# Attention of a transformer block: four runs instead of three, six fixed batches of values and sums, the context's product on GpSimd

## The chip, the cores and the metric

One Trainium2 chip; the program runs on all 8 cores, which exchange nothing. The metric is the device time of the slowest core, in microseconds (us).

## The reference, cut to what matters

```python
xn = layernorm(x)                                   # x: 2 x 2048 x 1024
q, k, v = xn @ Wq.T, xn @ Wk.T, xn @ Wv.T           # 32 query heads of 32, 8 key/value heads of 32
q, k = rope(q), rope(k)
scores = q . k / sqrt(32)                           # 4 query heads share one key/value head
scores = where(causal, scores, min)
attn = softmax(scores)
s = (attn @ v) @ Wo.T
g = silu((xn @ (qw * sw).T) + bias)
out = x + s * g
```

Everything is in fp32. Large products are computed from pairs of fp16 numbers (a high part and a rest), so each needs three matrix products.

## The kernel before

Four cores share one of the two batch elements. A core owns 32 of every 128 tokens: 512 queries (R). There are three phases, each a block with one instruction stream for each engine, in which semaphores order the work: the first phase (layer norm, projections, gate), `attention`, and `last_phase` (output projection, gate, residual).

`attention` goes through 8 key/value groups (HKV), each with 16 key tiles (NT) of 128 keys. Keys lie on the partitions; the columns are the own queries of the 4 heads of the group. Tile kt concerns only queries at or behind it, so it has 4 x (512 - 32 kt) columns: 2048 for tile 0, 1920 for tile 1, down to 128 for tile 15. The tiles of a group lie one behind the other in a stream of 17408 columns, which is cut into 34 banks (N_X) of 512 columns. The fp32 buffer `prob` holds one group's stream; the next group writes over it bank by bank.

For each bank, TensorE computes scores into one of three PSUM banks `p_sc` (L1091, with a causal product L1094), and ScalarE takes the exponential into `prob` (L1038). Beside it TensorE computes the score maxima of a group about 1.25 groups ahead (L855, L859), and VectorE reduces them (L868). The values' product of a tile (L1116, 4 heads, fp32, into `p_val`) is the context; the values of a tile are let out in batches: `values_at` gives the bank count at which a tile's goes out, three banks behind the tile's last one and rounded up to a whole batch of 4.

The softmax sums are columns' sums over the keys. GpSimd first adds tiles to each other within a run (L975; runs start at tiles 0, 5 and 10: RUN_FIRST), in place over the run's first tile, and TensorE then sums the run's first tile over the partitions with a product with ones (L1105, into `p_sum`). A run's addition of its second tile waits until the values of the run's first tile are done, since it overwrites that tile. `sums_at` gives the bank count at which a run's sum product goes out; where sums and values share a place, sums go first. The last group's additions are VectorE's.

At a group's end ScalarE copies `p_val` to `cx32` (L1023) and `p_sum` to `rsum` (L1017). SyncE sends the sums through DRAM so that VectorE can invert them spread over 128 partitions (L1057), and back, over all rows of `rsum`. VectorE multiplies `cx32` by `rsum` (L1062, `end_group`), ScalarE copies the product to fp16 (L1027, `high`), and GpSimd subtracts for the rest (L1002, `rest`). These steps of group g are put, by INVERT_BEHIND and END_BEHIND, into the engines' streams in the middle of group g+1. Each engine's stream is strictly in order: an instruction that waits holds up all behind it.

Lines that set the order: ScalarE's exponential of a bank waits for the previous group's values and sums that still need that place in `prob`; scores of bank n wait for exponential n - 3.

```python
            for n in range(N_BANKS):
                exponentials(n)
                for g in range(HKV - 1):
                    ...
                    if n == group_sums_at(g) + END_BEHIND + 1:
                        high(g)
```

## Time and profile before

| | us |
|---|---|
| time, median of 3 runs (602.4 to 605.62) | 604.42 |
| the profiled execution's own time | 601.05 |
| its span on the slowest core, core 4 | 599.3 |
| spans of the cores | 589.4 to 599.3 |
| busy: TensorE / VectorE / ScalarE / GpSimd | 499.5 / 443.2 / 304.6 / 344.9 |

The profile is of one execution, on its slowest core. Times in it are counted from the span's start; attention's exponentials run from 277.3 to 545.4. PE is TensorE, DVE VectorE, ACT ScalarE, POOL GpSimd, SP SyncE. PEclk is TensorE's granted clock as a share of 2.4 GHz, which is a mean over the stretch of the levels it was granted. Busy TensorE time includes waiting inside a pipeline, so shares over 80% need not mean that no time is free. A timeline merges instructions of the same kind that follow closely; "x4" is then four of them, the length is from the first's start to the last's end, and the shape is the first's.

### The profile page before, as it was taken

The page shows a single profiled execution, that of the slowest core. Times are in us where ns is not written, and L with a number is a line of the kernel's source. Part 1 is how long each engine was busy: PE and PEld are TensorE (multiplying, and loading weights), DVE is VectorE, ACT ScalarE, POOL GpSimd, SP SyncE. Part 2 cuts the span into 40 slices and gives each one's busy share as a digit, 9 for nine tenths or more (in the row PEclk, how much of TensorE's full clock was granted, in tenths as well). Part 3 has the DMA queues.
Part 4 walks back from the last instruction along what each step waited for, and adds up shares of the span by engine and source line. Part 5 has one row for each costly group of instructions (what it writes and reads, how often), then busy time and mean ns, then how long its engine had stood idle before and what let it go on. Part 6 is the DMA issues. An engine that isn't in the chain of part 4 may idle for free. (4 is left out here: it accounts for less than half of the span.)

```text
span 599.3 us, 9223 instructions; the slowest of 8 cores (589.4 to 599.3 us)
## 1 busy us (share of the span) xinstructions
PE 499.5 (83%) x3509; PEld 239.4 (40%) x3509; DVE 443.2 (74%) x726; ACT 304.6 (51%) x440; POOL 344.9 (58%) x164
## 2 busy tenths in 40 slices
PE   0669994889589996598989898899988898596997
PEld 0545764465234442243344433334343343223443
DVE  5899999999758998377687878587876877067042
ACT  2546472386057010854657675576666676564300
POOL 1225731258041824882998999799998999901000
PEclk9979999788768886686899998898989898888999
DMA  8990149868876146520000000000000000000321
GB/s 247 308 328 35 60 128 287 283 205 209 254 206 191 43 133 157 157 81 1 1 2 19 3 3 20 1 21 2 21 2 3 19 2 20 2 20 15 126 89 53
DMA packets 26148, 56.22 MB, mean 94 GB/s; under 512 B 6108, under 2 KB 12380, under 8 KB 25848
## 3 DMA queue, kind: packets, MB, share of 16 engines
q1 hardware_dynamic: 26104, 55.63, 30.9%
q8 instruction: 28, 0.46, 0.3%
q14 instruction: 16, 0.13, 0.1%
HBM read 49.14 MB, written 6.41 MB: 93 GB/s over the span
## 5 line engine op out<-in xcount | busy, mean ns | idle before, releaser
L975 POOL TENSOR_TENSOR prob<-prob 128x1920 f32<-128x1920 f32 (+12 forms) x91 | 213.8, 2350 | 27.8 <-PE p_val L1116 15.9
L1038 ACT ACTIVATE prob<-p_sc,exp_scale 128x512 f32<-128x512 f32 x272 | 167.2, 689 | 76.7 <-PE p_sc L1094 43.6
L868 DVE TENSOR_REDUCE mpart<-p_max 128x1 f32<-128x512 f32 (+2 forms) x270 | 148.2, 605 | 54.1 <-PE p_max L855 38.8
L1091 PE MATMUL p_sc<-qs,ks 98*128 98x512 f16 (+3 forms) x368 | 109.3, 342 | 6.3 <-ACT prob L1038 4.3
L855 PE MATMUL p_max<-ks,qs 96*128 96x512 f16 (+2 forms) x270 | 96.7, 366 | 14.6 <-DVE mpart L868 14.5
L1116 PE MATMUL p_val<-prob,vs 128*32 128x512 f32 (+15 forms) x1024 | 79.6, 429 | 0.0
L1091 PEld LDWEIGHTS p_sc<-qs,ks 98*128 98x128 f16 x368 | 34.5, 101 | 73.7 <-ACT prob L1038 39.7
L759 PE MATMUL acc<-wg,qs 128*128 128x256 f16 x384 | 49.1, 296 | 8.6 <-ACT qs L632 4.6
L759 PE MATMUL acc<-xown,w_out 128*128 128x512 f16 x192 | 52.3, 446 | 0.0
L759 PE MATMUL acc<-qs,wg 128*128 128x512 f16 x192 | 48.4, 409 | 0.0
L829 PE MATMUL acc<-wg,xown 128*128 128x512 f16 x128 | 42.5, 460 | 6.3 <-ACT z L730 6.3
L759 PEld LDWEIGHTS acc<-wg,qs 128*128 128x128 f16 x384 | 40.5, 106 | 16.3 <-issue 4.7
L375 POOL TENSOR_TENSOR xh<-z,xh 128x1024 f16<-128x1024 f32 x8 | 17.5, 2201 | 51.1 <-ACT xh L623 51.1
L1183 PE MATMUL out_acc<-w_out,qs 128*128 128x512 f16 x192 | 44.3, 396 | 1.0 <-PEq L905 1.0
L855 PEld LDWEIGHTS p_max<-ks,qs 96*128 96x128 f16 x270 | 27.3, 101 | 37.1 <-DVE mpart L868 23.6
L1116 PEld LDWEIGHTS p_val<-prob,vs 128*32 128x32 f32 x1024 | 27.0, 114 | 33.0 <-ACT prob L1038 15.5
L975 DVE TENSOR_TENSOR prob<-prob 128x1920 f32<-128x1920 f32 (+12 forms) x13 | 16.6, 1274 | 24.8 <-PE p_val L1116 24.0
L759 PEld LDWEIGHTS acc<-xown,w_out 128*128 128x128 f16 x192 | 21.3, 111 | 30.4 <-issue 30.4
L375 POOL TENSOR_TENSOR xh<-w_out,xh 128x1024 f16<-128x1024 f32 x8 | 17.5, 2189 | 27.4 <-ACT xh L623 27.4
L399 POOL TENSOR_TENSOR wg<-z,wg 128x1024 f16<-128x1024 f32 x8 | 17.9, 2247 | 25.5 <-ACT wg L671 25.5
L1105 PE MATMUL p_sum<-prob,ones 128*32 128x512 f32 (+2 forms) x192 | 19.5, 489 | 13.8 <-POOL prob L975 11.9
L1183 PEld LDWEIGHTS out_acc<-w_out,qs 128*128 128x128 f16 x192 | 19.3, 101 | 25.9 <-issue 5.0
(110 smaller groups left out, 696.6 us busy)
## 6 DMA issues: line engine op xcount, KB each, us to landing
wg<-in_wq SPq DMA_DIRECT2D x16, 512.0 KB, 10.3
z<-in_qw SPq DMA_DIRECT2D x16, 512.0 KB, 5.8
z<-in_x SPq DMA_DIRECT2D x8, 512.0 KB, 13.7
w_out<-in_x SPq DMA_DIRECT2D x8, 512.0 KB, 18.5
pairs<-pair SPq DMA_DIRECT2D x16, 256.0 KB, 2.4
w_out<-in_wo SPq DMA_DIRECT2D x8, 512.0 KB, 14.0
ks<-pairs SPq DMA_DIRECT2D x24, 128.0 KB, 3.6
cs<-in_tables SPq DMA_DIRECT2D x5, 512.0 KB, 5.5
```

Of the source, the lines that this page charges most:

```text
L375: nc.gpsimd.tensor_tensor(xh[:, n % 2, 1, :], xin(n // TT, n % TT), xh[:, n % 2, 0, :], ALU.subtract).then_inc(rest_done, 1)
L399: nc.gpsimd.tensor_tensor(wg[:, 1, k, :], raw, wg[:, 0, k, :], ALU.subtract).then_inc(gate_split, 1)
L759: last = nc.tensor.matmul(acc[group % ACC][:, 0:cols], lhsT, rhs, start=(n == 0), stop=(n == len(order) - 1))
L829: return nc.tensor.matmul(out, xown[:, a_, k, u // 2 * P:(u // 2 + 1) * P], wg[:, b_, k, u % 2 * TB:(u % 2 + 1) * TB], start=start, stop=stop)
L855: ins = nc.tensor.matmul(bank[:, 0:width], c["qs"][0:3 * DH, g, i, :, :].rearrange("p h q -> p (h q)"), c["ks"][0:3 * DH, g, block_ * TB:b ...
L868: nc.vector.reduce_max(into, bank[:, 0:width], AX.X).then_inc(c["max_taken"], 1)
L975: eng.tensor_tensor(total, total, prob[:, START[kt]:START[kt + 1]], ALU.add).then_inc(tile_added, 1)
L1038: nc.scalar.activation(prob[:, b * TB:(b + 1) * TB], p_sc[n % BANKS][:, :], ACT.Exp, scale=c["exp_scale"][:, 0:1]).then_inc(exp_done, 1)
L1091: ins = nc.tensor.matmul(out, ks[0:KS, g, kt * P:(kt + 1) * P], rows, start=True, stop=not diagonal)
L1105: ins = nc.tensor.matmul(p_sum[h * DH:(h + 1) * DH, k * OWN:R], c["ones"][:, :], by_heads(k)[:, :, h, :], start=(k == 0), stop=(k == RUN_F ...
L1116: ins = nc.tensor.matmul(p_val[h * DH:(h + 1) * DH, k * OWN:R], vs[:, k, g * DH:(g + 1) * DH], by_heads(k)[:, :, h, :], start=(k == 0), st ...
L1183: ins = nc.tensor.matmul(acc[n][:, :], cx[:, a_, g, t * P:(t + 1) * P], wo[:, b_, g, half * TB:(half + 1) * TB], start=(g == 0 and a_ + b_ ...
```

## The change

The runs start at tiles 0, 3, 7 and 11 (12 additions a group instead of 13). In the last group (ADDED_GROUPS = 7) nothing is added: TensorE takes the sum product of each of its 16 tiles by itself, and VectorE has no additions any more. Values and sums go out at six fixed places in a group of 34 banks: when 3, 9, 15, 20, 26 or 32 banks are scored. SUMS_BEHIND falls from 14 to 12. The context's product (`end_group`) moves from VectorE to GpSimd, after the addition of tile 6 of the next group; ScalarE's `high` and GpSimd's `rest` go two banks later than before. By the new rules a group's values go at bank 9 (tile 0), 15 (1, 2), 20 (3), 26 (4, 5, 6), 32 (7, 8, 9) and 37 (10 to 15), its sums at 26 (run 0), 37 (run 1) and 43 (runs 2 and 3), where 37 and 43 are banks 3 and 9 of the next group. Before, they alternated between even and odd groups: tile 0 at 8 or 10, the last run's sums at 44 or 46.

```diff
--- before.py
+++ after.py
@@ -64,16 +64,19 @@
 N_X = STREAM // TB
 BANKS = 3
 
-RUN_FIRST = (0, 5, 10)
-RUNS = len(RUN_FIRST)
-RUN_OF = [sum(f <= kt for f in RUN_FIRST) - 1 for kt in range(NT)]
-
-ADDITIONS = [max(kt, RUN_FIRST[RUN_OF[kt]] + 1) - RUN_OF[kt] for kt in range(NT)]
-
-
-BATCH = 4
+RUN_FIRST = (0, 3, 7, 11)
+ADDED_GROUPS = HKV - 1
+RUN_STEPS = [g * NT + kt for g in range(ADDED_GROUPS) for kt in RUN_FIRST] + list(range(ADDED_GROUPS * NT, HKV * NT))
+RUN_OF = [sum(first <= s for first in RUN_STEPS) - 1 for s in range(HKV * NT)]
+RUNS_UNTIL = [RUN_OF[g * NT + NT - 1] + 1 for g in range(HKV)]
+
+
+ADDITIONS = [max(s, RUN_STEPS[RUN_OF[s]] + 1) - RUN_OF[s] for s in range(ADDED_GROUPS * NT)]
+
+
+BATCH_AT = (3, 9, 15, 20, 26, 32)
 VALUES_BEHIND = 3
-SUMS_BEHIND = 14
+SUMS_BEHIND = 12
 LAST_SUMS_BEHIND = 8
 INVERT_BEHIND = 7
 END_BEHIND = 14
@@ -900,8 +903,6 @@
     KS = 3 * DH + 2
     STEPS = HKV * NT
     N_BANKS = HKV * N_X
-
-    POOL_STEPS = STEPS - NT
     with ExitStack() as stack:
         sb = lambda name, shape, dt: stack.enter_context(nc.sbuf_tensor(name, shape, dt))
         ps = lambda name, shape, dt: stack.enter_context(nc.psum_tensor(name, shape, dt))
@@ -936,17 +937,11 @@
 
             return prob[:, START[kt]:START[kt + 1]].rearrange("p (i h q) -> p i h q", h=G, q=OWN)
 
-        def run_of(s):
-            return s // NT * RUNS + RUN_OF[s % NT]
-
-        def additions(s):
-            return s // NT * (NT - RUNS) + ADDITIONS[s % NT]
-
         def last_tile(n):
-            return n // RUNS * NT + (RUN_FIRST + (NT,))[n % RUNS + 1] - 1
+            return (RUN_STEPS + [STEPS])[n + 1] - 1
 
         def whole_batches(banks):
-            return -(-banks // BATCH) * BATCH
+            return min(n for n in (banks // N_X * N_X + at for at in BATCH_AT + (N_X + BATCH_AT[0],)) if n >= banks)
 
         def values_at(s):
 
@@ -954,25 +949,13 @@
 
         def sums_at(n):
 
-            return whole_batches(banks_until(last_tile(n)) + (LAST_SUMS_BEHIND if n % RUNS == RUNS - 1 else SUMS_BEHIND))
+            if last_tile(n) >= ADDED_GROUPS * NT:
+                return max(values_at(last_tile(n)), ADDED_GROUPS * N_X + BATCH_AT[2])
+            return whole_batches(banks_until(last_tile(n)) + (LAST_SUMS_BEHIND if n + 1 in RUNS_UNTIL else SUMS_BEHIND))
 
         def group_sums_at(g):
-            return sums_at(g * RUNS + RUNS - 1)
-
-        def add(eng, s):
-
-            kt, first = s % NT, RUN_FIRST[RUN_OF[s % NT]]
-            k = kt - first
-            if k == 0:
-                return
-            total = prob[:, START[first] + k * P:START[first + 1]]
-            eng.wait_ge(exp_done, banks_until(s))
-            if k == 1:
-
-                eng.wait_ge(values_done, s)
-
-            wait(eng, tile_added, additions(s) - 1)
-            eng.tensor_tensor(total, total, prob[:, START[kt]:START[kt + 1]], ALU.add).then_inc(tile_added, 1)
+            return sums_at(RUNS_UNTIL[g] - 1)
+
 
         @block.sync
         def _(sp):
@@ -1001,18 +984,42 @@
                 pool.wait_ge(ctx_high, g + 1)
                 nc.gpsimd.tensor_tensor(cx[:, 1, g, :], cx32[:, :], cx[:, 0, g, :], ALU.subtract).then_inc(ctx_rest, 1)
 
-            rests = 0
+            def add(s):
+
+                kt, first = s % NT, RUN_STEPS[RUN_OF[s]] % NT
+                k = kt - first
+                if k == 0:
+                    return
+                total = prob[:, START[first] + k * P:START[first + 1]]
+                pool.wait_ge(exp_done, banks_until(s))
+                if k == 1:
+
+                    pool.wait_ge(values_done, s)
+
+                wait(pool, tile_added, ADDITIONS[s] - 1)
+                nc.gpsimd.tensor_tensor(total, total, prob[:, START[kt]:START[kt + 1]], ALU.add).then_inc(tile_added, 1)
+
+            def end_group(g):
+
+                pool.wait_ge(inverse_in, 16 * G * (g + 1))
+                pool.wait_ge(ctx_out, g + 1)
+                nc.gpsimd.tensor_tensor(cx32[:, :], cx32[:, :], rsum[:, :], ALU.mult).then_inc(ctx_done, 1)
+
+            ends, rests = 0, 0
             for s in range(STEPS):
-                if s < POOL_STEPS:
-                    add(nc.gpsimd, s)
-                if rests < HKV - 1 and banks_until(s) >= group_sums_at(rests) + END_BEHIND + 2:
+                if s < ADDED_GROUPS * NT:
+                    add(s)
+                if ends < HKV - 1 and banks_until(s) >= group_sums_at(ends) + END_BEHIND:
+                    end_group(ends)
+                    ends += 1
+                if rests < HKV - 1 and banks_until(s) >= group_sums_at(rests) + END_BEHIND + 4:
                     rest(rests)
                     rests += 1
 
         @block.scalar
         def _(act):
             def evacuate_sums(g):
-                act.wait_ge(sums_done, (g + 1) * RUNS)
+                act.wait_ge(sums_done, RUNS_UNTIL[g])
                 wait(act, ctx_done, g)
                 nc.scalar.activation(rsum[:, :], p_sum[:, :], ACT.Copy).then_inc(sums_evacuated, 1)
 
@@ -1034,7 +1041,7 @@
                 if held >= 0:
 
                     act.wait_ge(values_done, held + 1)
-                    act.wait_ge(sums_done, run_of(held) + 1)
+                    act.wait_ge(sums_done, RUN_OF[held] + 1)
                 nc.scalar.activation(prob[:, b * TB:(b + 1) * TB], p_sc[n % BANKS][:, :], ACT.Exp,
                                      scale=c["exp_scale"][:, 0:1]).then_inc(exp_done, 1)
 
@@ -1045,7 +1052,7 @@
                         evacuate_ctx(g)
                     if n == group_sums_at(g) + 1:
                         evacuate_sums(g)
-                    if n == group_sums_at(g) + END_BEHIND + 1:
+                    if n == group_sums_at(g) + END_BEHIND + 3:
                         high(g)
             evacuate_ctx(HKV - 1)
             evacuate_sums(HKV - 1)
@@ -1056,26 +1063,12 @@
                 dve.wait_ge(few_in, 16 * (g + 1))
                 nc.vector.reciprocal(few[:, :], few[:, :]).then_inc(few_inverted, 1)
 
-            def end_group(g):
-
-                dve.wait_ge(inverse_in, 16 * G * (g + 1))
-                nc.vector.tensor_tensor(cx32[:, :], cx32[:, :], rsum[:, :], ALU.mult).then_inc(ctx_done, 1)
-
-            added = POOL_STEPS
             for n in range(N_BANKS):
                 for m in pieces_between(n * TB, (n + 1) * TB):
                     take_maximum(nc, dve, c, p_max, m)
                 for g in range(HKV - 1):
                     if n == group_sums_at(g) + INVERT_BEHIND:
                         invert(g)
-                    if n == group_sums_at(g) + END_BEHIND:
-                        end_group(g)
-                while added < STEPS and banks_until(added) <= n:
-                    add(nc.vector, added)
-                    added += 1
-            while added < STEPS:
-                add(nc.vector, added)
-                added += 1
 
         @block.tensor
         def _(pe):
@@ -1096,14 +1089,17 @@
                     ins.then_inc(scored, 1)
 
             def sums(n):
-                g, k = n // RUNS, RUN_FIRST[n % RUNS]
+                g, k = RUN_STEPS[n] // NT, RUN_STEPS[n] % NT
                 if k == 0:
 
                     wait(pe, sums_evacuated, g)
-                pe.wait_ge(tile_added, additions(last_tile(n)))
+                if g < ADDED_GROUPS:
+                    pe.wait_ge(tile_added, ADDITIONS[last_tile(n)])
+                else:
+                    pe.wait_ge(exp_done, banks_until(last_tile(n)))
                 for h in range(G):
                     ins = nc.tensor.matmul(p_sum[h * DH:(h + 1) * DH, k * OWN:R], c["ones"][:, :], by_heads(k)[:, :, h, :],
-                                           start=(k == 0), stop=(k == RUN_FIRST[-1]))
+                                           start=(k == 0), stop=(n + 1 in RUNS_UNTIL))
                 ins.then_inc(sums_done, 1)
 
             def values(s):
@@ -1126,7 +1122,7 @@
                     scores(s, n, lo, hi)
                     for m in pieces_between(g * STREAM + lo, g * STREAM + hi):
                         score_maximum(nc, pe, c, p_max, m)
-                while summed < HKV * RUNS and sums_at(summed) <= n + 1:
+                while summed < len(RUN_STEPS) and sums_at(summed) <= n + 1:
                     sums(summed)
                     summed += 1
                 while valued < STEPS and values_at(valued) <= n + 1:
@@ -1134,7 +1130,7 @@
                     valued += 1
             for s in range(valued, STEPS):
                 values(s)
-            for n in range(summed, HKV * RUNS):
+            for n in range(summed, len(RUN_STEPS)):
                 sums(n)
 
 
```

## Rows read from the trace of the kernel before

**Rows 1.** Windows: length, busy PE, PEld, DVE, ACT, POOL; then PE's clock and DMA

```profile
319.30:352.80 33.50, 29.59 (x273) 13.16 (x275) 26.60 (x48) 22.38 (x37) 31.70 (x15) 1.00 0.04 10
352.80:388.80 36.00, 31.74 (x272) 12.95 (x265) 25.05 (x44) 22.03 (x37) 31.59 (x14) 0.91 0.03 9
...
422.30:457.20 34.90, 30.47 (x273) 12.65 (x269) 25.12 (x45) 22.03 (x37) 31.66 (x15) 0.95 0.04 10
...
490.70:526.60 35.90, 27.53 (x239) 10.28 (x235) 12.96 (x23) 21.92 (x37) 31.61 (x14) 0.85 0.04 9
```

**Rows 2.** GpSimd's instructions by shape: busy us, mean ns, idle before

```profile
L975 POOL TENSOR_TENSOR prob<-prob 128x1664 f32<-128x1664 f32 x7 | 26.0, 3712 | 1.0
L975 POOL TENSOR_TENSOR prob<-prob 128x1536 f32<-128x1536 f32 x7 | 25.6, 3657 | 1.0
L975 POOL TENSOR_TENSOR prob<-prob 128x1280 f32<-128x1280 f32 x7 | 20.2, 2891 | 1.2 <-POOL prob L975 1.2
L975 POOL TENSOR_TENSOR prob<-prob 128x1152 f32<-128x1152 f32 x7 | 18.4, 2626 | 1.0
...
L975 POOL TENSOR_TENSOR prob<-prob 128x640 f32<-128x640 f32 x7 | 10.8, 1538 | 1.2 <-POOL prob L975 1.0 <-PE p_val L1116 0.2
L975 POOL TENSOR_TENSOR prob<-prob 128x512 f32<-128x512 f32 x7 | 8.9, 1269 | 1.0
...
L1002 POOL TENSOR_TENSOR qs<-cx,qs 128x512 f16<-128x512 f32 x6 | 6.9, 1157 | 0.0
```

**Rows 3.** Timeline of GpSimd: start, length, what, idle time before it

```profile
352.75 16.08 POOL L975 TENSOR_TENSOR prob<-prob 128x1920 f32<-128x1920 f32 x4 [0.17 <-POOL prob L975]
...
388.81 4.25 POOL L975 TENSOR_TENSOR prob<-prob 128x1920 f32<-128x1920 f32 x1 [2.80 <-PE p_val L1116]
```

**Rows 4.** Timeline of ScalarE in groups 1, 2 and 3

```profile
332.65 1.25 ACT L1038 ACTIVATE prob<-p_sc,exp_scale 128x512 f32<-128x512 f32 x2
...
365.58 0.63 ACT L1027 ACTIVATE qs<-cx 128x512 f16<-128x512 f32 x1 [2.80 <-DVE cx L1062]
366.11 2.40 ACT L1038 ACTIVATE prob<-p_sc,exp_scale 128x512 f32<-128x512 f32 x4
...
390.38 0.60 ACT L1017 ACTIVATE rsum<-p_sum 128x512 f32<-128x512 f32 x1
...
401.64 0.63 ACT L1027 ACTIVATE qs<-cx 128x512 f16<-128x512 f32 x1 [0.24 <-DVE cx L1062]
```

**Rows 5.** Timeline of VectorE: the context's product (L1062), the last group's additions (L975)

```profile
362.34 3.20 DVE L1062 TENSOR_TENSOR cx<-cx,rsum 128x512 f32<-128x512 f32 x1
...
526.69 6.29 DVE L975 TENSOR_TENSOR prob<-prob 128x1920 f32<-128x1920 f32 x3 [19.45 <-PE p_val L1116]
...
539.11 0.68 DVE L1062 TENSOR_TENSOR cx<-cx,rsum 128x512 f32<-128x512 f32 x1
```

**Rows 6.** Timeline of TensorE: sum products (L1105) and value products (L1116)

```profile
337.01 1.12 PE L1116 MATMUL p_val<-prob,vs 128*32 128x288 f32 x16
...
340.30 1.07 PE L1105 MATMUL p_sum<-prob,ones 128*32 128x512 f32 x8
341.18 0.89 PE L1116 MATMUL p_val<-prob,vs 128*32 128x224 f32 x16
...
386.07 0.87 PE L1105 MATMUL p_sum<-prob,ones 128*32 128x192 f32 x8 [2.16 <-POOL prob L975]
...
523.99 0.87 PE L1105 MATMUL p_sum<-prob,ones 128*32 128x192 f32 x8 [4.84 <-POOL prob L975]
```

**Rows 7.** Timeline of ScalarE in the last group, and the chain that ended last

```profile
539.82 0.63 ACT L1027 ACTIVATE qs<-cx 128x512 f16<-128x512 f32 x1 [1.75 <-DVE cx L1062]
...
546.89 0.60 ACT L1023 ACTIVATE cx<-p_val 128x512 f32<-128x512 f32 x1 [1.52 <-PE p_val L1116]
549.96 0.60 ACT L1017 ACTIVATE rsum<-p_sum 128x512 f32<-128x512 f32 x1 [2.47 <-PE p_sum L1105]
...
550.86 44.35 PE out_acc L1183 x192
```

## The prediction

> **What bounds the kernel now.** I read the page first: four engines are busy for half to four fifths of the span and the chain that ended last holds only the output projection, which begins when the last group's sums are finished [rows 7]. So the question is what paces attention up to there. I cut it into windows at GpSimd's first addition of each key/value group (for group 7, whose additions VectorE makes, at VectorE's first) [rows 1]. GpSimd is busy 31.6 to 31.7 us in every window; windows are 33.5 us where it waits for nothing and 34.9 to 36.0 where it does. TensorE is busy 29.6 us in a window whose clock was granted in full. GpSimd's own timeline [rows 3] shows a seamless string: four additions in 16.08 us with 0.13 us between them, and at the border one hole, 2.80 us before group 3's first addition, waiting for TensorE's value product of tile 0. That product stands behind the sum product in TensorE's order, and the sum product waited 2.16 us for GpSimd's last addition [rows 6]. Where tile 0's product goes out a batch ahead of the sums (groups 2, 4, 6: bank 8 against 10) the hole is missing. So GpSimd is the pace: 13 additions, one subtraction, and at every other border a handover of 1.4 us (34.9 less 33.5), 2.8 us where TensorE's clock had fallen to 1.2 GHz while it idled (clock 0.91 and 0.85 in those windows) [rows 1, 6].
>
> **The change, part by part.** I count from the end of tile 0's value product of a group (time 0), when GpSimd may start that group.
>
> *Four runs instead of three.* Additions of tiles 3, 7 and 11 fall away, those of 5 and 10 come in. Gone: 3.71 + 2.63 + 1.54 = 7.88 us [rows 2]. New, of widths 1408 and 768: 128 columns cost 0.27 us ((3.71 - 2.63) / 4), so 2.89 + 0.27 = 3.16 and 1.54 + 0.27 = 1.81. GpSimd: -2.9 us a group. TensorE gets 1376 columns of sums instead of 1056, and 512 columns take 0.88 us (340.30 to 341.18, 1.72 ns each [rows 6]), so +0.55 us a group, in a window where it has 3.9 us free: nothing, unless that slack is gone.
>
> *The product on GpSimd.* +1.27 us a group, taken from the addition of the same width (512); the bounds are the subtraction's 1.16 and the next wider addition's 1.54. VectorE loses an operation that took it 3.20 us when it met an addition and 0.68 alone [rows 5]. While it ran, tile 4's addition took longer: 3.66 us where the slope from its neighbours gives 3.42. I credit 0.26 us.
>
> VectorE's product started at 362.34 and ended at 365.54 [rows 5], half a microsecond after tile 3's addition (the string from 352.75, 16.08 us less tile 4's 3.66 and a gap: 365.0 [rows 2, 3]). The Trainium skill ("SBUF — State Buffer", section "SBUF: two separate sides") says that VectorE with two SBUF inputs and GpSimd take one port pair by an exclusive lock, so that the loser blocks for the whole instruction. For VectorE the trace agrees. By that rule GpSimd would get back all of VectorE's 0.68 us, not 0.26, and six groups would be 2.5 us shorter than my sum.
>
> *So without any new wait* GpSimd's string is 33.5 - 7.88 + 4.97 + 1.27 - 0.26 = 31.6 us.
>
> *Six fixed batches.* Banks 9, 15, 20, 26, 32 and 37 (3 of the next group) carry values; both late sums of a group go at bank 43, which is bank 9 of the next group, ahead of its tile 0. So now every border has the handover that only every other one had: 1.4 us (the sum of 160 columns instead of 192 is 0.06 less; at half clock 2.8). That is a loss.
>
> *A new wait in ScalarE's queue.* This decides. ScalarE's copy of the finished context (`high`) stands after exponential 60, that is after bank 26 of the next group, and waits for the product. GpSimd reaches that product only after tile 6's addition. Its time: 16.08 less tile 3 (3.84) less 0.26 = 12.0 to the end of tile 4, then 0.13 + 3.16 + 0.13 + 2.89 = 18.3, then 0.13 + 1.27 = 19.7. ScalarE's time: in group 1 the exponential of bank 26 began at 332.65 [rows 4], 13.3 after 319.3. The new order adds one bank (0.57, from four exponentials in 2.40 [rows 4]) and the first run's sum (0.9), and drops the copy and its wait before it (1.1): 13.7, ended by 14.4. So ScalarE stands still from 14.4 to 19.7 with banks 27 on queued behind the copy. TensorE has three score banks: it fills 27 to 29 and stops at 30. The inverses are no cover or cause: the sums' evacuation at 390.38 had its product ready by 401.6 [rows 4], 11 us later, and here it would be at about 13, before 18.3.
>
> Who waits for that: GpSimd's next addition is tile 8, first of its run, and it waits for the value product of tile 7, which now goes at bank 32, after scores 30 and 31. Score 31 needs exponential 28. Copy from 19.75, exponential 27 from 20.3 (0.53 after the copy's start), 28 from 20.85 to 21.55, score 31 and its maxima to 22.0, tile 7's values 0.6 (tiles 7 and 8 took 1.12 [rows 6]) to 22.6. GpSimd wanted to start at 19.8: it idles 2.9 us. Before, VectorE's product cost ScalarE as much (2.80 us idle [rows 4]), but the values that GpSimd needed next had gone out ahead of it. The next run's values (tile 11) go at bank 37: 22.6 + 0.9 for tiles 8 and 9, five banks at 0.57, 0.7 for a sum, 0.9 for values come to 28, and GpSimd asks at 30.5: covered. Tile 3's product, at bank 20, is done about when GpSimd asks for it (8.5). A fallen clock after ScalarE's stop would add up to 0.5.
>
> The period: 31.6 + 2.9 + 1.4 = 35.9 us. From group 1 to group 7 there are six, and the last border will have the fallen clock as now (4.84 us of idling before 523.99 [rows 6]), +1.0: 216.4 us against 526.6 - 319.3 = 207.3 [rows 1, 5]: +9.1.
>
> *Group 0* has no product. Net one bank less up to the next group's start: -0.6.
>
> *Last group.* VectorE's additions go, and with them the tail: sums ended 3.1 us after the values (546.89 to 549.96 [rows 7]); now the sums of tiles 10 to 15 (672 columns) follow, 1.2: -1.9. ScalarE's 1.75 us wait for VectorE's product [rows 7] goes, as GpSimd has nothing queued there: -1.75. In the loop TensorE gets 3680 columns of sums, 6.3 us, less the 0.9 of the run it had: +5.4. Sum +1.8; bounds -1 (they hide in waits for ScalarE) and +3.5 (part at half clock).
>
> *Output projection*: 44.35 us [rows 7], unchanged.
>
> Sum: +9.1 - 0.6 + 1.8 = +10.3 us on the profiled execution's 601.05 (span 599.3), which is 3.4 below the median of the runs. On the median: 604.42 + 10.3 = 614.7.
>
> **Rivals.** *The stop doesn't reach GpSimd* (faster). The 2.9 us fall out of six periods: 6 x 33.0 + 1.0 = 199.0, which is -8.3; with -0.6 and +1.8 it makes -7.1, so 597.3. For it: the additions saved are certain and TensorE has slack. Against: it would need tile 7's values before 19.8, and bank 32 is behind ScalarE's stop. It decides from a stall of 2.9 - 10.3 / 6 = 1.2 us down. *Partly paid*: a stall of 1 to 1.5 us, about 604. *The clock falls at each border* (slower still): with TensorE idle twice a group, handover 2.8 and tile 7's values 0.5 later, up to +9 more: 623. For it: clocks 0.91 and 0.85 in the windows where TensorE waited; against: after the stop I leave it under 2 us of idling at the border.
>
> **Chances.** Forecast 0.72, the clock 0.08, partly paid 0.07, the stop hidden 0.13. The forecast's own range, from the last group's bounds, the product's and the clock's half microsecond: 608 to 621. Leaving out most of the hidden case, the range is 602 to 622. Under 0.5% (3 us) nothing can be told from no change: faster 0.14, same 0.07, slower 0.79.
>
> **What the new profile would show.** GpSimd: twelve additions a group, a product of 1.2 to 1.3 us between tiles 6 and 8, and two holes, near 2.9 us before tile 8 and 1.4 before tile 1, both released by the value product; a period near 36 us. ScalarE: about 5 us idle ahead of the copy, released by GpSimd's product. TensorE: its longest idle time behind exponentials in mid-group, under 2 us at the sums. Last group: sums for each tile, no VectorE additions. The forecast is wrong if ScalarE arrives at the copy less than 2 us before the product, if GpSimd starts tile 8 without a hole, or if the tile-wise sums cost more than 4 us.

## The result, and the profile after

The changed kernel took 637.48 us, median of 4 runs (631.64 to 646.09), against 605.02 for the kernel before (602.4 to 607.95): a ratio of 1.051 (95% interval 1.037 to 1.065), 5% slower. The forecast was 614.7 with 602 to 622 as its range. In some executions the cores of one die show a lower granted clock and take longer, as cores 2 and 3 do in the profiled one, so what follows is read from core 4, on the other die, and every ratio leaves such executions out, while the medians have all of them in.

The spans and granted clocks of all cores (a few of the lines):

```profile
core 2: 629.9 us, clock 0.837
...
core 4: 615.0 us, clock 0.908
...
die 0 (median of its cores): 627.5 us, clock 0.857
die 1 (median of its cores): 618.1 us, clock 0.895
```

The windows between GpSimd's first additions, as in [rows 1]; the last is from tile 0's values of group 7 to the output projection:

```profile
312.30:350.50 38.20, 31.85 (x279) 14.48 (x278) 26.35 (x45) 22.28 (x37) 29.72 (x14) 0.91 0.04 9
350.50:388.80 38.30, 31.61 (x280) 14.41 (x279) 26.35 (x45) 22.27 (x37) 29.75 (x15) 0.91 0.04 9
...
426.90:464.70 37.80, 30.89 (x279) 14.12 (x278) 26.35 (x45) 22.27 (x37) 29.69 (x15) 0.91 0.03 9
...
503.90:541.30 37.40, 28.82 (x247) 11.73 (x246) 15.44 (x24) 21.95 (x37) 29.69 (x14) 0.84 0.04 9
541.30:569.30 28.00, 24.07 (x301) 10.58 (x298) 0.25 (x1) 17.22 (x29) 2.42 (x2) 0.97 0.04 11
```

GpSimd's work per group fell, from 31.7 to 29.7 us, and the period rose: it was between 33.5 and 36.0 us in [rows 1], and it is between 37.4 and 39.2 now. From group 1 to group 7 it is 541.3 - 312.3 = 229.0 us against 207.3: +21.7. The last group takes 28.0 us instead of 24.2: +3.8.

GpSimd by shape (busy us, mean ns, idle time before and what ended it), against [rows 2]:

```profile
L1000 POOL TENSOR_TENSOR prob<-prob 128x1536 f32<-128x1536 f32 x7 | 24.1, 3440 | 2.2 <-ACT prob L1045 1.1 <-POOL prob L1000 1.0
L1000 POOL TENSOR_TENSOR prob<-prob 128x1408 f32<-128x1408 f32 x7 | 22.2, 3174 | 1.0
...
L1000 POOL TENSOR_TENSOR prob<-prob 128x1024 f32<-128x1024 f32 x7 | 16.5, 2351 | 32.2 <-PE p_val L1112 31.4 <-ACT prob L1045 0.8
...
L1000 POOL TENSOR_TENSOR prob<-prob 128x768 f32<-128x768 f32 x7 | 12.6, 1806 | 1.0
...
L1006 POOL TENSOR_TENSOR cx<-cx,rsum 128x512 f32<-128x512 f32 x6 | 7.6, 1261 | 0.0
```

The 1024 columns are tile 8, the first addition of its run. Ahead of it GpSimd idles 32.2 us in all, 31.4 of it released by TensorE's value product: 5.2 to 5.6 us in each of groups 1 to 5, 3.87 in group 6. GpSimd's timeline of one group, against [rows 3]:

```profile
320.88 9.78 POOL L1000 TENSOR_TENSOR prob<-prob 128x1536 f32<-128x1536 f32 x3 [0.17 <-POOL prob L1000]
330.62 1.26 POOL L1006 TENSOR_TENSOR cx<-cx,rsum 128x512 f32<-128x512 f32 x1
337.48 2.35 POOL L1000 TENSOR_TENSOR prob<-prob 128x1024 f32<-128x1024 f32 x1 [5.60 <-PE p_val L1112]
...
350.54 4.26 POOL L1000 TENSOR_TENSOR prob<-prob 128x1920 f32<-128x1920 f32 x1 [1.56 <-PE p_val L1112]
```

Both forecast holes are there: 1.56 us at the border, and 5.60 before tile 8, where 2.9 was forecast. What happens in that hole is in the timelines of the three other engines. ScalarE, against [rows 4] (L1045 is the exponential, L1034 the copy):

```profile
326.66 0.69 ACT L1045 ACTIVATE prob<-p_sc,exp_scale 128x512 f32<-128x512 f32 x1 [2.11 <-PE p_sc L1084]
331.91 0.63 ACT L1034 ACTIVATE qs<-cx 128x512 f16<-128x512 f32 x1 [4.57 <-POOL cx L1006]
332.45 0.67 ACT L1045 ACTIVATE prob<-p_sc,exp_scale 128x512 f32<-128x512 f32 x1
333.35 2.08 ACT L1045 ACTIVATE prob<-p_sc,exp_scale 128x512 f32<-128x512 f32 x3 [0.23 <-PE p_sc L1087]
```

VectorE, in place of [rows 5]: it makes the next group's shift from the score maxima, four small operations (L880 to L889, `make_shift`):

```profile
327.66 0.22 DVE L880 TENSOR_REDUCE full<-mpart 128x16 f32<-128x64 f32 x1
327.92 2.78 DVE L882 TENSOR_SCALAR mpair<-full 128x16 f16<-128x16 f32 x1
330.73 1.18 DVE L884 SCALAR_TENSOR_TENSOR mpair<-full,mpair 128x16 f16<-128x16 f32 x1
331.94 0.21 DVE L889 STREAM_TRANSPOSE mrows<-mpair 128x32 f16<-128x32 f16 x1
```

TensorE, against [rows 6], and the window in which its clock had fallen (the mean granted clock is the third number from the end):

```profile
327.68 0.34 PE L858 MATMUL p_max<-ks,qs 96*128 96x384 f16 x1 [0.22 <-DVE mpart L871]
...
332.39 0.61 PE L858 MATMUL p_max<-ks,qs 96*128 96x512 f16 x1 [4.14 <-DVE mpart L871]
...
336.13 1.19 PE L1112 MATMUL p_val<-prob,vs 128*32 128x288 f32 x8
```

```profile
331.40:338.20 6.80, 5.81 (x37) 3.05 (x41) 4.48 (x10) 3.85 (x6) 1.20 (x2) 0.50 0.01 1
```

ScalarE stands for 4.57 us as forecast, until 331.9. But what TensorE waits for last isn't ScalarE, as had been forecast: it stands 4.14 us for VectorE's maxima, and VectorE stands in two operations on 16 columns. The first ends at 330.70 as tile 6's addition does (330.66), the second at 331.91 as GpSimd's product does (331.88). Then all three start at once. The granted clock had fallen before TensorE's stop was over and stays at 0.50, which is 1.2 GHz, until 338.2, so that tile 7's values take 1.19 us and come at 337.3.

The last group and the chain's last long piece, against [rows 7]:

```profile
567.32 0.60 ACT L1030 ACTIVATE cx<-p_val 128x512 f32<-128x512 f32 x1 [0.76 <-PE p_val L1112]
568.41 0.60 ACT L1024 ACTIVATE rsum<-p_sum 128x512 f32<-128x512 f32 x1 [0.50 <-PE p_sum L1101]
```

```profile
569.32 41.61 PE out_acc L1179 x192
```

The sums end 1.1 us after the values (3.1 before), yet the group is 3.8 us longer.

Two groups of this kernel have one of the two stops alone. Group 0 has neither product nor copy. On six of the eight cores VectorE's shift met tile 6's addition there, and the hole before tile 8 is 4.0 to 5.8 us all the same. Core 7, also on the other die:

```profile
301.36 2.40 DVE L882 TENSOR_SCALAR mpair<-full 128x16 f16<-128x16 f32 x1
304.45 0.61 PE L858 MATMUL p_max<-ks,qs 96*128 96x512 f16 x1 [2.76 <-DVE mpart L871]
309.54 2.35 POOL L1000 TENSOR_TENSOR prob<-prob 128x1024 f32<-128x1024 f32 x1 [5.81 <-PE p_val L1112]
```

On cores 4 and 5 the same operation took 0.25 us in group 0, and GpSimd waited 0.8 us before tile 8, for ScalarE. In group 6 TensorE has no maxima left to make, and only ScalarE's copy stops it (the shift is late there too, but nothing waits behind it). Core 4:

```profile
524.72 0.61 PE L1084 MATMUL p_sc<-qs,ks 98*128 98x128 f16 x2 [5.38 <-ACT prob L1045]
527.30 2.35 POOL L1000 TENSOR_TENSOR prob<-prob 128x1024 f32<-128x1024 f32 x1 [3.87 <-PE p_val L1112]
```

### The profile page after: what moved, and what is told of

Its sections match the earlier page's. It is cut to its first block and busy times, and to the rows that moved or that the text cites. A ratio compares the mean times of both kernels' runs of the same rounds, so it can differ in the third digit from the quotient of the medians.

```text
span 629.9 us, 9510 instructions; the slowest of 8 cores (611.9 to 629.9 us)
## 1 busy us (share of the span) xinstructions
PE 520.8 (83%) x3669; PEld 252.8 (40%) x3669; DVE 422.3 (67%) x706; ACT 305.8 (49%) x440; POOL 331.8 (53%) x164
## 5 line engine op out<-in xcount | busy, mean ns | idle before, releaser
L1000 POOL TENSOR_TENSOR prob<-prob 128x1920 f32<-128x1920 f32 (+5 forms) x84 | 192.0, 2285 | 70.1 <-PE p_val L1112 61.6
L1045 ACT ACTIVATE prob<-p_sc,exp_scale 128x512 f32<-128x512 f32 x272 | 168.8, 693 | 107.8 <-PE p_sc L1084 73.4
L1084 PE MATMUL p_sc<-qs,ks 98*128 98x512 f16 (+3 forms) x368 | 120.5, 375 | 9.8 <-ACT prob L1045 7.3
L858 PE MATMUL p_max<-ks,qs 96*128 96x512 f16 (+2 forms) x270 | 105.9, 403 | 19.6 <-DVE mpart L871 19.2
L1112 PE MATMUL p_val<-prob,vs 128*32 128x512 f32 (+15 forms) x1024 | 81.9, 457 | 0.0
L1084 PEld LDWEIGHTS p_sc<-qs,ks 98*128 98x128 f16 x368 | 37.1, 108 | 75.1 <-issue 38.9
L762 PE MATMUL acc<-xown,w_out 128*128 128x512 f16 x192 | 49.1, 425 | 1.6 <-DVE xown L494 1.6
L1112 PEld LDWEIGHTS p_val<-prob,vs 128*32 128x32 f32 x1024 | 31.9, 124 | 38.2 <-issue 23.4
L762 PE MATMUL acc<-qs,wg 128*128 128x512 f16 x192 | 45.8, 393 | 0.0
L1101 PE MATMUL p_sum<-prob,ones 128*32 128x160 f32 (+15 forms) x352 | 34.8, 498 | 8.1 <-POOL prob L1000 8.1
L762 PEld LDWEIGHTS acc<-xown,w_out 128*128 128x128 f16 x192 | 20.4, 107 | 29.7 <-issue 20.1
L402 POOL TENSOR_TENSOR wg<-z,wg 128x1024 f16<-128x1024 f32 x8 | 17.9, 2248 | 25.7 <-ACT wg L674 25.7
L1087 PE MATMUL p_sc<-causal 128*128 128x128 bf16 x128 | 31.4, 247 | 0.0
```

The source lines that it names most:

```text
L762: last = nc.tensor.matmul(acc[group % ACC][:, 0:cols], lhsT, rhs, start=(n == 0), stop=(n == len(order) - 1))
L858: ins = nc.tensor.matmul(bank[:, 0:width], c["qs"][0:3 * DH, g, i, :, :].rearrange("p h q -> p (h q)"), c["ks"][0:3 * DH, g, block_ * TB:b ...
L1000: nc.gpsimd.tensor_tensor(total, total, prob[:, START[kt]:START[kt + 1]], ALU.add).then_inc(tile_added, 1)
L1045: nc.scalar.activation(prob[:, b * TB:(b + 1) * TB], p_sc[n % BANKS][:, :], ACT.Exp, scale=c["exp_scale"][:, 0:1]).then_inc(exp_done, 1)
L1084: ins = nc.tensor.matmul(out, ks[0:KS, g, kt * P:(kt + 1) * P], rows, start=True, stop=not diagonal)
L1087: ins = nc.tensor.matmul(out[:, 0:P], c["causal"][:, 1, :], c["causal"][:, 0, :], start=False, stop=True)
```

## The experiments

Twelve kernels ran, in four sets; each ratio is to the kernel before on the same chip. The first set of four asks whether ScalarE's stop is the loss, and takes parts of the change alone.

**Copy later.** In the changed kernel only:

```diff
-                    if n == group_sums_at(g) + END_BEHIND + 3:
+                    if n == group_sums_at(g) + END_BEHIND + 9:
                         high(g)
```

> The changed kernel with one number changed: ScalarE's fp16 copy of the context stands after exponential 66 (bank 32) instead of 60 (bank 26). If the loss is ScalarE's stop at that copy with TensorE's fallen clock behind it, GpSimd's hole before tile 8 (5.6 us later than its string would have it) goes, the half-speed stretch of 6.8 us in mid-group goes or halves, the period falls from 38.2 to about 33.2 us, and the time by 25 to 31 us, to 603 to 608. If instead TensorE is the bound by its extra sums and batches (rival), or the product on GpSimd itself costs the time, the period stays at 37 us or more and the time over 625.

Measured: 623.13 us, ratio 1.034 (1.025 to 1.042), against 1.051 for the whole change: 1.7% less, not 4 to 5%. And it didn't come from the place that was changed. On core 4 the periods are 38.3 to 40.1 us, where 33.2 was expected, the hole before tile 8 is 5.38 us, and from group 1's first addition to the output projection it is 258.1 us, against 257.0 in the changed kernel. What differs is group 0 above all, 31.3 us on all eight cores, up to 37.1 in the changed kernel. VectorE and ScalarE of core 4:

```profile
325.27 2.79 DVE L882 TENSOR_SCALAR mpair<-full 128x16 f16<-128x16 f32 x1
328.10 1.19 DVE L884 SCALAR_TENSOR_TENSOR mpair<-full,mpair 128x16 f16<-128x16 f32 x1
```

```profile
330.72 2.07 ACT L1045 ACTIVATE prob<-p_sc,exp_scale 128x512 f32<-128x512 f32 x3 [5.44 <-PE p_sc L1087]
```

ScalarE does not wait at the copy any more, but for scores, 5.44 us, as TensorE waits for VectorE. Taking away the forecast's cause alone brings nothing back in the groups.

**Product back on VectorE**, in the changed kernel, by the rule that placed it before (here bank 23 of the next group); GpSimd's `end_group` is taken out, which isn't shown:

```diff
+            def end_group(g):
+                dve.wait_ge(inverse_in, 16 * G * (g + 1))
+                dve.wait_ge(ctx_out, g + 1)
+                nc.vector.tensor_tensor(cx32[:, :], cx32[:, :], rsum[:, :], ALU.mult).then_inc(ctx_done, 1)
...
+                    if n == group_sums_at(g) + END_BEHIND:
+                        end_group(g)
```

> The changed kernel with the context's product back on VectorE (at bank 23 of the next group); four runs, six batches and tile-wise sums stay, and so does the place of ScalarE's copy (bank 26). If the stop is the cause, it falls to under 1 us, GpSimd's string is 30.3 us and the period 32 to 33: 596 to 602. If the batches or the sums cost the time (rival), it stays over 620.

Measured: 609.91, ratio 1.007 (1.003 to 1.011). Most of the loss goes with the product's move, but not all: 596 to 602 was expected, and no gain is left of the saved additions. On core 4 ScalarE waited only 1.6 us for the product in all groups together, and yet a hole of 5.6 to 5.8 us stands before tile 8 in three of groups 1 to 6. In group 2 the shift's second operation took 2.84 us; in groups 3 and 5 VectorE's product did, 3.26 and 3.32 us, with the maxima queued behind it.

**Only the product** on GpSimd, in the kernel before: GpSimd's `end_group` as in the change, VectorE's taken out, GpSimd's subtraction two banks later (not shown), and

```diff
-                    if n == group_sums_at(g) + END_BEHIND + 1:
+                    if n == group_sums_at(g) + END_BEHIND + 3:
                         high(g)
```

> The kernel before with only the product on GpSimd, and ScalarE's copy and GpSimd's subtraction two banks later, as in the change. ScalarE stops at the copy for 5 to 8 us in every group, but the value product that GpSimd asks for next (tile 10's, at bank 34 or 36) has 8 or 9 banks to come after the stop and is asked for at 29 us. Theory: string 34.8 us, plus 0 to 2 us of waiting, so the period grows by 1.3 to 3 us and the time to 612 to 625. Rival (the product is a cost only by its own 1.27 us): 610 to 613. Rival (it is the batches that make the loss): no change, 604.

Measured: 616.83, ratio 1.026 (1.020 to 1.032). On core 4 ScalarE waited 43.7 us for the product in six groups, up to 8.7 us in one, and the periods are 35.7 to 37.9 us.

**Only four runs**, in the kernel before:

```diff
-RUN_FIRST = (0, 5, 10)
+RUN_FIRST = (0, 3, 7, 11)
```

> The kernel before with runs from tiles 0, 3, 7, 11 and nothing else changed. Theory (GpSimd is the pace): its string falls by 2.9 us a group, the mean period from 34.4 to 31.6 to 32.5, the time by 10 to 18 us, to 587 to 594. Rival (TensorE has no slack, so fewer additions give nothing back): within 4 us of the kernel before.

Measured: 576.31, ratio 0.961 (0.956 to 0.966): 4% faster, more than expected. A stretch of the middle groups of this kernel (core 4), and one of the kernel before:

```profile
313.90:493.30 179.40, 169.19 (x1549) 73.87 (x1546) 137.24 (x250) 125.80 (x210) 161.47 (x72) 0.97 0.05 11
```

```profile
319.30:490.70 171.40, 154.09 (x1353) 65.93 (x1355) 129.50 (x232) 111.30 (x185) 158.34 (x71) 0.95 0.04 10
```

ScalarE did 210 instructions in 179.4 us, one in 0.854 us; before, 185 in 171.4, one in 0.926. TensorE is busy 94% instead of 90%, and its clock is 0.97. So the pace seems to have gone from GpSimd to TensorE, which the kernel with five runs below tests.

The second set of four takes the other parts alone, and tests the new theory: in mid-group TensorE has two waits of the same length, and either is enough. VectorE's shift is shut out by GpSimd's operations, and ScalarE's copy waits for GpSimd's product.

**Only the batches**, in the kernel before:

```diff
-BATCH = 4
+BATCH_AT = (3, 9, 15, 20, 26, 32)
-SUMS_BEHIND = 14
+SUMS_BEHIND = 12
...
-            return -(-banks // BATCH) * BATCH
+            return min(n for n in (banks // N_X * N_X + at for at in BATCH_AT + (N_X + BATCH_AT[0],)) if n >= banks)
```

> The kernel before with only the six fixed batches (and the sums 12 banks behind instead of 14). GpSimd's string stays 33.5 us and each border now has the handover of 1.4 us: period 34.9 against 34.4, and VectorE's shift at bank 27 may meet another GpSimd operation. Theory: plus 0.5 to 3 us a group, 603 to 620. Rival (fewer batches save TensorE time that counts): 594 to 599.

Measured: 608.79, ratio 1.019 (1.003 to 1.034). From group 1 to 7 core 4 took 217.2 us against 207.3, 1.65 us more a group. The shift's first operation took 0.96 us on average there, not longer than before, so these 1.65 us have another cause, and it stays open.

**Only the last group's sums**, made from the changed kernel with runs, batches, SUMS_BEHIND, the product and its places as before (the last group's sums start at bank 14 instead of 15; parts of the edit aren't shown):

```diff
-RUN_FIRST = (0, 3, 7, 11)
+RUN_FIRST = (0, 5, 10)
-BATCH_AT = (3, 9, 15, 20, 26, 32)
+BATCH = 4
...
```

> The kernel before with only the last group's sums tile by tile; VectorE adds nothing there. The last group took 24.2 us from tile 0's values to the output projection before and 28.0 after the whole change. If the tile-wise sums alone make that, the time grows by 3 to 4 us, to 603 to 605; if it is the batches there, by 0 to 1.5.

Measured: 606.26, ratio 1.013 (1.002 to 1.023). On core 4 the last group took 27.7 us (521.5 to 549.2) instead of 24.2: the sums alone make the loss there.

**Both stops taken away**, in the changed kernel: the copy after bank 32, and GpSimd waits with tile 6's addition for the shift.

```diff
                 pool.wait_ge(exp_done, banks_until(s))
+                if kt == 6:
+                    pool.wait_ge(c["shift_done"], s // NT + 2)
...
-                    if n == group_sums_at(g) + END_BEHIND + 3:
+                    if n == group_sums_at(g) + END_BEHIND + 9:
```

> The changed kernel with ScalarE's copy after bank 32 and with one wait added: GpSimd starts tile 6's addition only when VectorE has made the next group's shift. New theory: TensorE stops in mid-group for two waits of the same length, ScalarE's copy behind GpSimd's product, and score maxima behind VectorE's shift, which is shut out of the shared port by tile 6's addition (2.78 us for 16 columns) and then by the product (1.18). Taking away the copy's wait alone gave 12 us. With both away the exponential 28 follows 27 within 2.5 us instead of 6, the half-speed stretch in mid-group goes, the added wait costs GpSimd about 1 us, the period is 33.5 to 35 and the time 602 to 611. Rival (the added wait on the pacing engine only costs): over 622.

Measured: 606.23 against 602.52 for the kernel before on that chip, with no interval. It is the copy-later kernel with a wait added to the engine that sets the pace, and on core 4 it is faster by 17.6 us from group 1's first addition to the output projection (240.5 against 258.1). VectorE, GpSimd and one window:

```profile
326.83 0.17 DVE L882 TENSOR_SCALAR mpair<-full 128x16 f16<-128x16 f32 x1
327.05 0.18 DVE L884 SCALAR_TENSOR_TENSOR mpair<-full,mpair 128x16 f16<-128x16 f32 x1
```

```profile
327.60 2.89 POOL L1002 TENSOR_TENSOR prob<-prob 128x1280 f32<-128x1280 f32 x1 [1.05 <-DVE mrows L889]
330.45 1.27 POOL L1008 TENSOR_TENSOR cx<-cx,rsum 128x512 f32<-128x512 f32 x1
331.68 2.34 POOL L1002 TENSOR_TENSOR prob<-prob 128x1024 f32<-128x1024 f32 x1
```

```profile
382.10:417.10 35.00, 31.38 (x279) 13.92 (x278) 22.62 (x45) 22.14 (x37) 29.67 (x15) 0.94 0.04 10
```

The two operations take 0.17 and 0.18 us. GpSimd pays 1.05 us for it, and the hole before tile 8 is gone. What is left against the kernel before is 3.3 us in six periods (210.6 against 207.3) and 5.7 in the last group (29.9 against 24.2), so the two stops are not the whole loss.

**Only the shift's stop taken away**: the added wait without the later copy.

> The changed kernel with only the added wait for the shift. The shift is made at once (two operations under 0.7 us together), but ScalarE's copy still waits for the product, now 1.1 us later. If both stops end together in the changed kernel, removing this one alone gives next to nothing: the hole before tile 8 stays at 4 to 6 us, the time within 12 us of the changed kernel's, 620 to 635. If VectorE's shift was the whole cause, the hole goes and the time is under 611.

Measured: 629.34, ratio 1.046 (1.032 to 1.059), the same as the whole change within the intervals; from group 1's first addition to the output projection core 4 took 257.2 us against 257.0. This is the forecast's own cause by itself, so its price can be read: VectorE, TensorE, the clock after it, GpSimd:

```profile
323.51 0.17 DVE L882 TENSOR_SCALAR mpair<-full 128x16 f16<-128x16 f32 x1
323.72 0.17 DVE L884 SCALAR_TENSOR_TENSOR mpair<-full,mpair 128x16 f16<-128x16 f32 x1
```

```profile
329.66 0.61 PE L1086 MATMUL p_sc<-qs,ks 98*128 98x128 f16 x2 [4.30 <-ACT prob L1047]
...
331.80 2.78 PE L1114 MATMUL p_val<-prob,vs 128*32 128x288 f32 x22
```

```profile
328.00:334.80 6.80, 5.14 (x37) 2.48 (x38) 1.41 (x3) 3.63 (x6) 2.01 (x2) 0.52 0.00 0
```

```profile
327.11 1.26 POOL L1008 TENSOR_TENSOR cx<-cx,rsum 128x512 f32<-128x512 f32 x1
333.16 2.35 POOL L1002 TENSOR_TENSOR prob<-prob 128x1024 f32<-128x1024 f32 x1 [4.79 <-PE p_val L1114]
```

TensorE stands 4.30 us for ScalarE at score 30, and then runs at 1.2 GHz. The hole is 4.79 us, where 2.9 had been worked out at full clock: 1.9 more. From 329.66 to the end of tile 7's values at 333.0 TensorE worked 3.3 us at 1.2 GHz. At 2.4 GHz that would be half, so 1.7 of the 1.9 us are the clock by this estimate.

The last four move the product, and look for the fastest kernel.

**Product one tile earlier**, in the changed kernel (after tile 5's addition):

```diff
-                if ends < HKV - 1 and banks_until(s) >= group_sums_at(ends) + END_BEHIND:
+                if ends < HKV - 1 and banks_until(s) >= group_sums_at(ends) + END_BEHIND - 2:
```

> The changed kernel with GpSimd's product one tile earlier (after tile 5's addition). ScalarE's copy is free 3 us earlier, but the shift at bank 27 now meets the product first and then tile 6's addition. First theory (ScalarE's stop is the cause): the hole before tile 8 shrinks from 5.6 to under 2 us, the time to 610 or less. New theory (either of two stops is enough): VectorE's shift ends only when tile 6's addition does, at about 19.8 us, the hole stays at 4 us or more, the time at 620 to 637.

Measured: 626.46, ratio 1.035 (1.016 to 1.053), with 5.6 us idle before tile 8 as before. VectorE of core 4:

```profile
332.38 0.98 DVE L882 TENSOR_SCALAR mpair<-full 128x16 f16<-128x16 f32 x1
333.38 2.81 DVE L884 SCALAR_TENSOR_TENSOR mpair<-full,mpair 128x16 f16<-128x16 f32 x1
```

The order of the two lengths is turned round with the order of GpSimd's two operations: first a short one, the rest of the product, then a long one, tile 6's addition. ScalarE's copy had waited only 1.55 us, so the hole comes from the shift.

**Five runs**, in the kernel before:

```diff
-RUN_FIRST = (0, 5, 10)
+RUN_FIRST = (0, 3, 6, 9, 12)
```

> The kernel before with five runs (tiles 0, 3, 6, 9, 12). With four runs GpSimd is busy 192 of 218 us in the seven groups and TensorE 208: the pace has gone to TensorE. Theory: one addition less a group gives nothing and its 0.4 us of sums cost a little: within 1% of the four runs' 576. Rival (GpSimd's string is still the pace): 563 to 568.

Measured: 586.0, ratio 0.968 (0.958 to 0.978), against 0.961 with four: no further gain from one addition less.

**Four runs and the product**, in the kernel before: the edits of *only four runs* and *only the product* together.

> The kernel before with four runs and the product on GpSimd (copy and subtraction two banks later), batches of four and the last group as before. If the product on GpSimd costs by the stop of ScalarE's copy whatever the batches are, the time is 585 to 600 against 576 with four runs alone. If it hurts only with the six batches, it is within 3 us of 576.

Measured: 608.64, ratio 1.002 (0.996 to 1.008). The product's move undoes the whole 4% without any new batches; on core 2 ScalarE waited 29.9 us for it in six groups. 585 to 600 was expected, so it costs more than that.

**Four runs, copy later**, in the kernel before:

```diff
-RUN_FIRST = (0, 5, 10)
+RUN_FIRST = (0, 3, 7, 11)
...
-                if rests < HKV - 1 and banks_until(s) >= group_sums_at(rests) + END_BEHIND + 2:
+                if rests < HKV - 1 and banks_until(s) >= group_sums_at(rests) + END_BEHIND + 6:
...
-                    if n == group_sums_at(g) + END_BEHIND + 1:
+                    if n == group_sums_at(g) + END_BEHIND + 5:
```

> The kernel before with four runs, and ScalarE's copy and GpSimd's subtraction four banks later than before. In the four-run kernel VectorE's product still meets an addition of GpSimd (3.55 us against 0.7) and ScalarE stands 2.8 us at the copy behind it, six times. Theory: with the copy later that wait goes, but VectorE's maxima wait for the same addition, as with the two stops of the changed kernel: the ratio to the kernel before stays near the 0.961 of the four runs alone, 0.95 to 0.965. Rival (ScalarE's wait is what costs): 2.8 us in each of six groups, ratio 0.935 to 0.945.

Measured: 581.47, ratio 0.968 (0.962 to 0.973), just above the 0.95 to 0.965 expected. Taking away ScalarE's wait behind VectorE's product brings nothing. The rival is out; the four runs alone stay the fastest kernel, 4% ahead of the kernel before and 9% ahead of the changed one.

All ratios together. The last column is core 4's time from group 1's first addition to the output projection, in microseconds; it leaves out group 0 and all that lies outside the groups:

| kernel | ratio to the kernel before | core 4, groups 1 to 7 |
|---|---|---|
| the kernel before | 1 | 231.6 |
| the whole change | 1.051 | 257.0 |
| ... copy later | 1.034 | 258.1 |
| ... shift first | 1.046 | 257.2 |
| ... both (of the medians) | 606.23 / 602.52 = 1.006 | 240.5 |
| ... product one tile earlier | 1.035 | 251.2 |
| ... product back on VectorE | 1.007 | 239.6 |
| only four runs | 0.961 | 213.6 |
| only the product / the batches / the last sums | 1.026 / 1.019 / 1.013 | 244.1 / 242.8 / 233.8 |
| four runs and the product | 1.002 | 236.6 |
| five runs / four runs, copy later | 0.968 / 0.968 | 215.6 / 217.9 |

## Why the prediction was wrong

The direction and the place were right: slower, by a hole of GpSimd's before tile 8 in each group, released by the value product. The size was a third: +10.3 forecast, +32 on the medians.

*The bound now*: right. With four runs alone, less work on GpSimd shortened the whole by 4%.

*Additions saved*: right. 3.17 and 1.81 us for the new shapes (forecast 3.16 and 1.81), and tile 4's 3.44 instead of 3.66 (forecast: 0.26 less). By the exclusive lock of the Trainium skill ("SBUF — State Buffer", section "SBUF: two separate sides") I had worked out 0.68 back for GpSimd. The trace shows 0.22. But in the kernel before VectorE's product ended at 365.54 and the addition beside it had started at 365.14, so no more than 0.40 us could be blocked: my 0.68 was misread, and the rule isn't decided on this side.

*Product's length*: 1.26 us (forecast 1.27). *Handover*: 1.56 us at the borders (forecast 1.4).

*ScalarE's stop*: right in time. Product ended 19.55 us after the group's start (forecast 19.7), the copy began at once, the next exponential at 20.1 (forecast 20.3).

*The stall of 2.9 us*: this is the step that failed, twice. First, the fallen clock after the stop was bounded at 0.5 us. TensorE stood over 4 us in each group and then ran at 1.2 GHz through the scores and values that GpSimd waited for. The kernel with ScalarE's stop alone shows the hole at 4.79 us, 1.9 more than forecast, of which the clock is some 1.7; group 6 of the changed kernel, with no maxima to make, shows 3.87. Second, I looked only at who waits for GpSimd's results, and not at who waits for its port. The shift's two operations on 16 columns took 2.78 and 1.18 us instead of 0.17 each, and TensorE waited for the maxima queued behind them. The trace of before held the warning. The same operation there (VectorE from 291 to 500 us)

```profile
L879 DVE TENSOR_SCALAR mpair<-full 128x16 f16<-128x16 f32 x6 | 9.4, 1559 | 0.2
```

took 1.56 us on average for 16 columns. I had quoted the port's rule for VectorE's product and not applied it to the rest of VectorE's stream; for those two operations it holds to 0.05 us. With both together the hole is 5.6 us: 2.9, the 1.9, and 0.8 more, as the maxima of banks 28 to 31 had still to be made. Each stop alone costs as much as both (258.1 and 257.2 us against 257.0 from group 1 on), and without either 16.5 us go (240.5). Why the shift meets tile 6's addition near its start in every group is argued, not shown: the fixed batches tie bank 27, where the shift is made, to the group's start. The batches alone, with the old runs, did not lengthen it.

*The period*: 38.2 against 35.9. Six of them, 229.0 against 216.4, are 12.6 us of the miss.

*Last group*: +3.8 against +1.8. The tail shrank as forecast (from 3.1 to 1.1 us). The sums of tiles 0 to 9 in the loop were priced at 6.3 us and took 7.0 on core 4 (2.62 + 0.91 + 1.98 + 1.50, their pieces in TensorE's timeline). The 1.75 us credited for ScalarE's wait at the copy was the term most off: that wait went, but ScalarE now waits for scores, as TensorE has the larger batches to work off, 3.24, 2.82 and 1.92 us at a time. In the kernel with only this part the group grew by 3.5.

*Group 0*: forecast -0.6; cores 4 and 5 had 31.3 us instead of 33.8, and the other six 35.5 to 37.1. There the shift's stop is at work alone, as shown with the result: its first operation took 1.45 to 2.54 us instead of 0.25. On cores 0, 6 and 7 the granted clock was 0.81 before that stop, from 276 to 295 us, where core 4 had 0.95 and more. Why it was lower there is open.

*Output projection*: forecast unchanged at 44.35 us. It took 41.6, at a granted clock of 1.00 instead of 0.94.

*The sum*: core 4's span grew by only 15.7 us (599.3 to 615.0): the six periods and the last group gave +25.5, an earlier first addition -4.5, group 0 -2.5, the projection -2.7. Core 7's grew by 35.0: +25.7, +7.6, +3.4 and -1.7 in the same order. The time before attention's first addition comes from code that wasn't changed, and no run here explains its -4.5 and +7.6.

*Rivals*: the one with the clock had the right place (tile 7's values, 0.5 us) at a quarter of its price, and put the weight on the border, where 1.56 us were lost as forecast. The faster one needs both stops away, and even then it is 606 (ratio 1.006), not 597.

## What to carry to other kernels

Before an operation is moved to GpSimd, look on VectorE's stream for small operations that take far longer than their columns, and ask which GpSimd instruction ends at the same moment. If they stand ahead of something that TensorE waits for, GpSimd's long instructions are on the path although no semaphore says so. When taking away the named wait brings little, look for a second of the same length beside it, and take both away; and price a stop of TensorE with the clock that follows it. Apply one part of a change at a time: here one part of five, the four runs, was worth 4%, and the rest took 9% back.

## What the runs showed of the hardware

- VectorE's scaling of 16 fp32 columns to fp16 took 0.17 us free and up to 2.79 us beside a GpSimd addition. Its operation with two inputs on the same columns took 0.17 free, 1.18 beside a product of 1.26 us, and 2.81 beside an addition of 2.88. Beside GpSimd's instructions the reduction (0.22 us) and the transposition (0.21) kept their length in every kernel. The Trainium skill ("SBUF — State Buffer", section "SBUF: two separate sides") has an exclusive lock for a VectorE operation in a two-port mode or with two SBUF inputs. The delays of the operation with two inputs agree with it; those of the scaling do if it ran in such a mode, which no run here shows.
- The other way round the loss was small: GpSimd's addition beside the end of VectorE's product took 3.69 us in group 2 of the kernel before and 3.43 in group 0, where there is no product. The two overlapped by 0.40 us.
- During the 4.14 us in which TensorE stood the granted clock fell, and it stayed at 0.50 (1.2 GHz) from 331.4 to 338.2. In the kernel before, after a wait of 1.66 us for maxima that ended at 366.2, the clock was 0.50 from 368.7 to 372.1 us.
